# Attention stage of a two-layer kernel: the router's modulated rows made by two Pool products instead of transposes back

## The edit

The transposes back (`rows_back`) and the copies out of PSUM go. The table of modulation rows, which is broadcast from memory to all partitions, gets two rows more (layer 1's scale plus one and its shift), so each of its eight loads carries eight rows instead of six and the arena grows by 256 columns. Two slots after a group's last chunk Pool multiplies `xn_b` by the scale's row into the first copy in `row`, then adds the shift's row in place. Both stand in Pool's list ahead of the reciprocal root of the next group. ACT makes the second copy out of the first. DVE, before it overwrites `xn_b`, waits for the multiply of the group before.

```diff
-        self.rows = sb("rows", [P, NB, 6, D])
+        self.rows = sb("rows", [P, NB, 8, D])
...
# mixer, where DVE makes the rows of modulation
+                    v.tensor_scalar(rk[:, SCALE1, :], mrow[:, 1, 4, :], 1.0, None, ALU.add)
+                    v.tensor_copy(rk[:, SHIFT1, :], mrow[:, 1, 3, :])
...
# Pool: a scatter's first wait, and slot m
-                    read(pool, ("row", q))
+                    wait(pool, "r_twin", q + 1)
...
+                if m - 2 in ends_at:
+                    q = ends_at[m - 2]
+                    s, c0, n = groups[q]
+                    mine = row[:, s * NC + c0:s * NC + c0 + n, 0, 0:D]
+                    wait(pool, "b_xn", q + 1)
+                    g.tensor_tensor(mine, xn_b[:, 0:n, :], over_chunks(k.rows[:, s, 6, :], n), ALU.mult).then_inc(S["r_mod"], 1)
+                    wait(pool, "r_mod", 2 * q + 1)
+                    g.tensor_tensor(mine, mine, over_chunks(k.rows[:, s, 7, :], n), ALU.add).then_inc(S["r_mod"], 1)
                 if m in ends_at:
                     q = ends_at[m]
...
# ACT
-                    filled(act, ("row", q))
-                    src = bank_of(("row", q))[:, 0:n * P].rearrange("p (c d) -> p c d", c=n)
-                    ac.activation(row[:, s * NC + c0:s * NC + c0 + n, 0, 0:D], src, ACT.Copy)
-                    ac.activation(row[:, s * NC + c0:s * NC + c0 + n, 1, 0:D], src, ACT.Copy).then_inc(S["u_act"], 1)
+                    wait(act, "r_mod", 2 * (q + 1))
+                    mine = row[:, s * NC + c0:s * NC + c0 + n, :, 0:D]
+                    ac.activation(mine[:, :, 1], mine[:, :, 0], ACT.Copy).then_inc(S["r_twin"], 1)
...
# DVE, ahead of the write to xn_b
+                        wait(dve, "r_mod", 2 * (q - 1) + 1)
...
# PE
-                    rows_back(ends_at[m - 3])
```

More of the change, by code:

```diff
@@ L57, in __init__ @@
         self.mod = sb("mod", [P, 2, 6, NB])
-        self.rows = sb("rows", [P, NB, 6, D])
+        self.rows = sb("rows", [P, NB, 8, D])
         self.gate_rows = self.rows[:, :, 3:6, :].rearrange("p b k d -> p k b d")
-        self.mod_rows = nc.dram_tensor("mod_rows", (NB, 6 * D), F32).ap()
+        self.mod_rows = nc.dram_tensor("mod_rows", (NB, 8 * D), F32).ap()
         self.lg = sb("lg", [P, NT, NE])
@@ L70, in __init__ @@
         self.attn_b = sb("attn_b", [P, 2])
-        self.arena = sb("arena", [P, 19040])
+        self.arena = sb("arena", [P, 19296])
         self.x_keep = nc.dram_tensor("x_keep", (NB, P, NC * D), F32).ap()
@@ L117, in mixer @@
     half_neg, eps, wait = k.half_neg, k.eps, k.wait
-    RES_G, RES_B, GA0, GB0, GA1, GB1 = range(6)
+    RES_G, RES_B, GA0, GB0, GA1, GB1, SCALE1, SHIFT1 = range(8)
     ROOT_EPS = 16.0 * EPS ** 0.5
@@ L142, in mixer @@
         cT = sb("cT", [P, 2 * NB]); cu = sb("cu", [P, 2 * NB])
-        rk = sb("m_rk", [NB, 6, D])
+        rk = sb("m_rk", [NB, 8, D])
         st1 = sb("st1", [P, NC, 6]); mv1 = sb("mv1", [P, NC, 2]); ve1 = sb("ve1", [P, NC]); rs1 = sb("rs1", [P, NC]); nm1 = sb("nm1", [P, NC])
@@ L171, in mixer @@
             "s_ss", "s_rr", "o_x", "l2_st", "l2_ag", "l2_ve", "l2_rs", "l2_xn", "r_mx", "r_mi"))
-        assert at[0] <= 19040
+        assert at[0] <= 19296
         BEGIN, END = -2 * NC - 2, NT + 4
@@ L226, in sync_program @@
             for b in range(NB):
-                sp.dma_start(rows[:, b].rearrange("p k d -> p (k d)"), k.mod_rows[b:b + 1, :].broadcast_to([P, 6 * D])).then_inc(S[f"rows_in{b}"], 16)
+                sp.dma_start(rows[:, b].rearrange("p k d -> p (k d)"), k.mod_rows[b:b + 1, :].broadcast_to([P, 8 * D])).then_inc(S[f"rows_in{b}"], 16)
             for dst, key in ((k.attn_w, "attn_w"), (k.attn_b, "attn_b"), (k.bv, "bv"), (k.bo, "bo"), (k.wr, "wr"), (k.br, "br"), (k.iota, "iota"), (k.dest, "dest"), (k.tri, "tri"),
@@ L988, in layer1 @@
            + ("u_mm", "u_act", "u_dve", "v_gate", "n_stats", "n_mv", "n_ve", "n_rs", "n_xn", "n_t", "n_h",
-              "sc_mm", "sc_max", "sc_exp", "p_t", "p_act", "p_rinv", "pv_mm"),
+              "sc_mm", "sc_max", "sc_exp", "p_t", "p_act", "p_rinv", "pv_mm", "r_mod", "r_twin"),
            counting_on=("x_new", "b_stats", "b_mv", "b_ve", "b_rs", "b_xn", "q_max", "q_at", "q_diff", "q_exp", "q_mask", "q_ms", "q_base",
@@ L1023, in after_mixer @@
             late[0] += n
-            assert late[0] <= 19040
+            assert late[0] <= 19296
             return k.carve(late[0] - n, shape)
@@ L1118, in layer1 @@
                 used(("lg", ends_at[m - 3]), "u_dve")
-                used(("row", ends_at[m - 3]), "u_act")
             if m - 4 in ends_at:
@@ L1127, in layer1 @@
         totals = {"u_mm": len(use), "u_act": acts[0], "u_dve": dves[0] - 1, "pv_mm": 1 + NT, "sc_mm": 2 + NT, "sc_exp": 1 + NT, "a_set": 1, "f_cnt": 1, "e_tab": 1,
-                  "q_mask": 2 * G, "p_act": NT, "q_queued": 16 * 2 * NT, "e_step": 12}
+                  "q_mask": 2 * G, "r_mod": 2 * G, "r_twin": G, "p_act": NT, "q_queued": 16 * 2 * NT, "e_step": 12}
         totals |= {n: NB for n in ("v_gate",)}
@@ L1324, in body @@
                     if q >= 2:
-                        filled(act, ("row", q - 2))
+                        filled(act, ("lg", q - 2))
                     elif first:
@@ L1701, in logits @@
                 mm.then_inc(S["u_mm"], 1)
[L1703 to L1707, removed]
             def ranks(q):
```

## What the kernel has to compute

```python
h = _layernorm(x) * (1 + ca) + sa
x = x + ga * attention(h)
h = _layernorm(x) * (1 + cb) + sb          # the rows in question
logits = h @ Wr.T + br                     # router, 8 experts
top_v, top_i = top_k(logits, 2); top_w = softmax(top_v)
x = x + gb * layernorm(h + sum_over_2(top_w * expert(h)))
```

## Baseline

| what | value |
|---|---|
| device time, median of 3 | 641.99 us |
| the profiled execution's own time / its span | 642.69 us / 640.9 us |
| mean granted TensorE clock | 0.943 |
| PE busy | 552.0 us (86%) |
| DVE busy | 430.5 us (67%) |
| ACT busy | 351.0 us (55%) |
| POOL busy | 267.3 us (42%) |
| q0, the queue of Pool's indirect DMAs | 4320 packets, 8.99 MB |

### One profiled run, no edit

The page is one execution under the profiler, slowest core; times in us unless marked ns, Lnnn a source line. Parts: engine busy times, 40 slices in busy tenths (PEclk is TensorE's granted clock), DMA queues, the critical chain, the costliest instruction groups (busy, mean ns, idle before and its releaser), DMA issues.

```text
span 640.9 us, 13885 instructions
## 1 busy us (share of the span) xinstructions
PE 552.0 (86%) x3521; PEld 459.6 (72%) x3521; DVE 430.5 (67%) x1631; ACT 351.0 (55%) x988; POOL 267.3 (42%) x323
## 2 busy tenths in 40 slices
PE   5689999999898989978689999983499999999593
PEld 3467777778687777767457777773499999999441
DVE  3634848676766756667658999997366666666267
ACT  4657493848575665734445665551266666656224
POOL 2211423041424142322102766667266666677333
PEclk9879999999999999989989999996599999999797
DMA  8499999993000000000054111111222222222383
GB/s 278 138 239 174 164 168 160 174 157 82 13 1 18 2 18 2 17 1 18 16 174 137 43 40 40 40 44 50 58 61 73 70 68 72 70 70 68 108 211 100
DMA packets 76003, 55.05 MB, mean 86 GB/s; under 512 B 10520, under 2 KB 68888, under 8 KB 75664
## 3 DMA queue, kind: packets, MB, share of 16 engines
q1 hardware_dynamic: 70352, 43.39, 35.2%
q0 software_dynamic: 4320, 8.99, 4.2%
q10 hardware_dynamic: 1248, 1.71, 0.7%
HBM read 40.88 MB, written 31.58 MB: 113 GB/s over the span
## 4 chain that ended last, share of the span: by engine, by line
PE 56%; issue 17%; DVE 16%; POOL 4%; DMA 4%; ACT 2%; ACTq 0%; DVEq 0%; POOLq 0%; SPq 0%
PE bank L1799 11%; PE bank L1817 10%; PE bank L646 3%; PE bank L748 3%; PE bank L1669 3%; PE bank L1685 3%; PE bank L648 3%; PE bank L647 3%; PE bank L745 2%; PE bank L1675 2%; POOL queue L1224 1%; PE bank L740 1%; DMA arena<-in_conv_w 1%; PE bank L1790 1%; PE bank L699 1%
## 5 line engine op out<-in xcount | busy, mean ns | idle before, releaser
L281 POOL TENSOR_TENSOR arena<-arena,half_neg 128x1 f32<-128x1 f32 x32 | 17.5, 548 | 198.1 <-ACT arena L417 198.1
L1264 POOL DMA_INDIRECT results<-arena x71 | 76.1, 1072 | 53.9 <-ACT arena L1363 49.6
L1799 PE MATMUL bank<-front,arena 128*128 128x128 f32 x568 | 77.8, 281 | 1.7 <-issue 1.4
L1817 PE MATMUL bank<-h_all,front 128*128 x568 | 75.2, 275 | 0.2 <-issue 0.2
L1224 POOL DMA_INDIRECT queue<-arena,pos x64 | 63.0, 984 | 29.0 <-issue 13.8
L1799 PEld LDWEIGHTS bank<-front,arena 128*128 128x128 f32 x568 | 70.6, 195 | 4.3 <-issue 3.3
L646 PE MATMUL bank<-h_hi,wc_hi 128*128 128x512 f32 x128 | 59.9, 468 | 13.5 <-ACT arena L411 12.2
L1817 PEld LDWEIGHTS bank<-h_all,front 128*128 128x128 f32 x568 | 69.0, 192 | 0.3 <-issue 0.3
L1582 DVE COPY arena<-arena 128x516 f32 x71 | 34.8, 490 | 43.7 <-PE bank L1799 34.8
L411 ACT ACTIVATE arena<-bank,arena 128x512 f32<-128x512 f32 x32 | 22.0, 687 | 57.1 <-PE bank L648 57.0
L647 PE MATMUL bank<-h_hi,wc_lo 128*128 128x512 f32 x128 | 53.2, 415 | 0.0
(11 more groups left out here) (265 smaller groups left out, 1458.5 us busy)
## 6 DMA issues: line engine op xcount, KB each, us to landing
queue<-in_pad_rows SPq DMA_DIRECT2D x8, 2178.0 KB, 35.2
arena<-queue SPq DMA_DIRECT2D x71, 66.0 KB, 1.9
rows<-mod_rows SPq DMA_DIRECT2D x8, 384.0 KB, 6.0
x_keep<-x SPq DMA_DIRECT2D x8, 256.0 KB, 2.0
arena<-in_w SPq DMA_DIRECT2D x1, 2048.0 KB, 9.0
h_all<-in_w SPq DMA_DIRECT2D x1, 2048.0 KB, 8.1
h_all<-results SPq DMA_DIRECT2D x8, 256.0 KB, 4.9
arena<-results SPq DMA_DIRECT2D x8, 256.0 KB, 5.1
```

Source lines behind the costliest of these rows:

```text
L1264: pool.indirect_dma_start(k.results, bass.IndirectOffsetOnAxis(ap=xg[:, c, D:D + 1].bitcast(I32), axis=0), yw[:, c, :], None).then_inc(S[f ...
L1799: mm = t_.matmul(bank[(2 if g < NG // 2 else 6) + p][:, g * P:g * P + P], wc[:, p, g * P:g * P + P], xt[:, p, :], start=True, stop=True)
L1817: mm = t_.matmul(bank[4 + p][:, 0:D], ht[:, p, g * P:g * P + P], w2[:, e, g, :], start=(g == 0), stop=(g == NG - 1))
```

## Expected

PE was taken to bound the attention stage, with Pool replacing it in steady turns. Scatters' stretch +7, first scatter 0.5 sooner and start costs 0.3 summed to +6.8 us: 648.8 us, 80% range 644.5 to 653.

## Measured

The edit cost 1.9% of the run time.

The changed kernel takes 654.23 us (median of 10 runs, 650.84 to 658.17) against 642.1 us of the kernel before (10 runs). The ratio is 1.0193, with a 95% interval of 1.0155 to 1.0230: slower by 12.1 us. The forecast was 648.8 us with a range up to 653.0.

A forecast was written before the change was run, and what follows sets the result against it.

The forecast's parts named there:

- The last scatter releases the experts' stage, and nothing changes behind it: End of Pool's scatters: Pool's list sets when the experts' stage starts, and the time behind the last scatter stays unchanged.
- In the tail Pool has no idle time to swallow work, so three pairs of products add 4.3 us in full: Tail of the scatters' stretch: Pool has no idle time, so three pairs of products add 4.3 us in full.
- PE is the limit of the attention stage, and Pool replaces it: Attention stage: PE, busy 19.93 of 20 us, is the limit; Pool replaces it in the steady part, voiding PE's saving there.
- A turn becomes 7.2 to 7.3 us, by Pool's list: Steady part: scatters 4.8, products 1.4, root 0.8, gap 0.2 make about 7.2 to 7.3 us, against some 7.1 before.
- The products bring 20 us to Pool between the first and the last scatter, and 13 us of idle time swallow their part: Scatters' stretch: fourteen pairs bring 20 us, idle 13 us swallow part; 104.1 becomes 111 us, so +7.
- leftover waits: Waits on Pool that don't vanish would add one or two us, beside the sum.
- The first scatter comes 0.5 us sooner: Start of the attention stage's scatters: the first one comes about 0.5 us sooner.
- Larger loads and two small VectorE operations near the start cost 0.3 us: Near the start: larger loads of the rows and two small DVE operations cost perhaps 0.3 us.
- forecast sum of 6.8 us: Whole kernel: scatters' stretch +7, first scatter about 0.5 us sooner, start perhaps 0.3 us more, together +6.8 us.

## Review

### Why the prediction was wrong: right in direction and in the tail, a third of the size in the steady turns

The main cause is the two products on Pool. With the transposes back and both copies kept and the products added alone, the kernel took 653.0 us; with the products taken out of the changed kernel it took 642.2 us, as before the change (642.0 in the same comparison). They act in two ways. In the tail they fill Pool's list: 26.90 us became 31.19. In the steady turns they hold up VectorE, which had no time to give: two of its small operations take 0.48 us more a turn, and a turn grew by 0.51 us, from 7.08 to 7.59. Pool's list alone would have made it 7.34.

Point by point:

- **The last scatter releases the experts' stage, and nothing changes behind it.** Right. The stretch of scatters grew from 104.05 to 114.79 us, and from its end to the end of the span it was 187.3 us before and 186.4 after.
- **In the tail Pool has no idle time to swallow work, so three pairs of products add 4.3 us in full.** Right: 26.90 us before, 31.19 after, +4.29 us.
- **PE is the limit of the attention stage, and Pool replaces it.** This step failed. It was read from PE's 19.93 busy of 20 us, and VectorE's 18.45 was passed over. VectorE, at many small operations with gaps of a few hundredths of a microsecond between them, waited only 0.5 us in 75: it was full. Taking 0.27 us from each of its two row maxima a group in the kernel before brought a turn from 7.08 to 6.87 us and the time from 641.7 to 637.3 us; only then did VectorE wait for PE, 2.6 us in 75. Taking the transposes from PE with no product on Pool brought 7.03 us and no time at all.
- **A turn becomes 7.2 to 7.3 us, by Pool's list.** The turn became 7.59 us. The floor of Pool's list is 7.34 us, seen in every turn of the changed kernel once its maximum was shortened: four scatters 4.9, products 1.5 where 1.43 was put (740 ns each instead of the mixer's 638), root 0.7, gap 0.2. That much was nearly right. The missed term is VectorE's operations that stand still while Pool is at work. A pair of masked-rank products of 128x16, 0.26 us by itself, takes 0.80 to 0.84 us in every second turn and ends just behind Pool's add. Without the add it took 0.26 us in every turn, and every second turn was 0.54 us shorter. So the ten steady turns gave +5.1 us where the forecast's turns give 1 to 2.
- **The products bring 20 us to Pool between the first and the last scatter, and 13 us of idle time swallow their part.** The 20 us were 20.6. The idle time was the term that was mis-sized: Pool waited for the held-up VectorE, and only 9.8 us were swallowed. With the shorter maximum in the changed kernel 12.6 us were. The prediction named leftover waits of one or two us as a risk beside its sum; they came to some 3.
- **The first scatter comes 0.5 us sooner.** It came 0.6 us later after the end of the mixer (24.64 against 24.01 us); without the products it was 24.03. Again the relief of PE was worth nothing. That the first pairs of products cause the delay is shown by their removal; by which of the two ways was not separated.
- **Larger loads and two small VectorE operations near the start cost 0.3 us.** Not to be seen: with the table of eight rows and no product on Pool the ratio to before was 1.0002, give or take 0.0024.

Against the forecast sum of 6.8 us the stretch of scatters thus gave 3.7 us more, and the start of the scatters 1.1 more.

The hold of the 128x256 products on the pair agrees with the Trainium skill, SBUF — State Buffer, section Who interferes with whom: a VectorE instruction with two inputs in SBUF contends with a GpSimd instruction that reads SBUF, and one with at most one such input, outside the two-port modes, does not. For the first half this case's traces have the 0.80 to 0.84 us beside the add. For the second they have one turn: with one input read from PSUM the pair took 0.23 us wholly beside an add of 0.73 us. In the other nine turns of that kernel the pair stood elsewhere, so they say nothing on it. And not every Pool instruction that reads SBUF holds the pair up: Pool's reciprocal root of 128x2, 0.72 us with both inputs in SBUF, had a pair begin 0.15 us into it that took 0.26 us, as if alone. There the measurement decides.

What stays open: the other lengthened operation, the addition of epsilon to two variances (233 to 439 ns in the mean), ends 0.14 us after one of Pool's scatters in most of its long cases, and just after the multiply in others. It has one tensor input, so the pair's two inputs in SBUF don't explain it, and it was not isolated. With Pool's add left out it stayed long (455 ns, 0.22 us over before) while the turn was 7.31 us, 0.23 over before, which fits that it holds the turn there, but this is argued and not shown. The traces' stretches account for 11.4 us of the 12.1, with 0.9 us less behind the last scatter and some 1.6 us more outside the span in the profiled runs. With the add left out the kernel took 651.4 us, 4 us more than its stretch of scatters explains; that stays open too.

### What to carry to other kernels

Before work is moved to an engine with idle time, add up its list for one turn of the loop and for the tail separately: idle time that is a wait inside the turn swallows part of the work, and a tail without idle time swallows none. Don't take the engine with the highest busy share as the limit: every engine that hardly ever waits may be it. Here the one with many small operations was full at 92%. Take a little work from each such engine by itself, and see which one shortens the turn. And work that moves to Pool can lengthen VectorE's operations, so look at those that run beside it, by shape, before and after.

### What the runs showed of the hardware that was not expected

A VectorE pair of 128x16 with both inputs in SBUF, which takes 0.26 us alone, took 0.80 to 0.84 us when it began within 0.02 us of a 128x256 Pool addition of 0.73 to 0.78 us. It took 0.26 us when it began in the last 0.07 us of one. The held-up pairs ended 0.02 to 0.12 us behind the addition, which looks like a wait for the whole of it and not like a shared rate. Phase decides, so this loss came in every second turn only. Beside Pool's 128x2 reciprocal root of 0.72 us the same pair took 0.26 us.

A broadcast operation of 128x256 on Pool took 638 ns in the mixer and 735 to 740 ns in the attention stage; why was not tried.

With the shorter maximum in the changed kernel the same pair was held up even longer, 0.96 or 0.97 us in six of ten turns: it began 0.18 us before Pool's multiply and ended 0.04 us behind it. It cost nothing there, as Pool's list had become the limit.
